# Audio tower layer on one core: Gram blocks masked and summed on VectorE, the square root issued behind the expert banks, the scaled rows stored transposed

## The chip, the cores and the metric

The kernel runs on one core of one Trainium2 chip. The metric is the device time of one execution in microseconds (us); lower is better. The core's engines are TensorE (PE in the rows, PEld for its weight loads), VectorE (DVE), ScalarE (ACT), GpSimd (POOL) and SyncE (SP), which only issues DMAs. Each engine runs its own queue in order and meets the others by semaphores.

## What is computed

Input `x` is (128, 64, 750). Windows of eight time steps are pooled by a softmax over scores `x . w`, which gives 94 tokens of 64 features for each of 128 batches. Then comes an attention block in which queries and keys are also orthonormalised by QR, and a routed feed-forward block, each behind a layer norm and added to its input.

```python
pooled = jnp.sum(xp * softmax(xp @ w + b, axis=2), axis=2)          # windows of 8 time steps
qkv = (x @ w_qkv.T + b_qkv).reshape(b, n, 3, h, hd).transpose(2, 0, 3, 1, 4)   # 8 heads of 8
qgr, _ = jnp.linalg.qr(q)
kgr, _ = jnp.linalg.qr(k)
attn_grass = jnp.einsum('bhnd,bhmd->bhnm', qgr, kgr) ** 2 * grassman_scale
dots = jnp.einsum('bhnd,bhmd->bhnm', q, k)
a = concat([dots * scale, dots ** 2 * riem_scale, attn_grass]), batch norm, conv_w over the 24 maps
out = softmax(a) @ v, projected; then h + ffn(layernorm(h)) with one of 16 experts per batch
```

All arithmetic that the change touches is in float32.

## The kernel before

Three stages run one after the other, each in a block of its own with a barrier between them. Setup of constants comes first (to 26 us in the profile).

**Pooling and projection** (`pool_project`). The 128 batches are 64 pairs. There are 32 steps `i`; each handles an even and an odd pair: TensorE spreads the pooling weights (L385), VectorE multiplies the even pair (`product`, L580), ScalarE copies the weights of the odd pair (L492) and GpSimd multiplies it (L549), and VectorE reduces both (`pooled`, L584). Every two steps one chunk of four pairs is ready. Chunk `c` is centred on TensorE (`centre`, L397, into the PSUM bank `ps_c`) in step 2c+3. In step 2c+4 come its variance (L403), the token rows (L414) and their way out through VectorE (`rows_out`, L609, into `tok`). In step 2c+5 TensorE forms the chunk's Gram matrices, 32 by 32 per four heads (`grams`, L426, again in `ps_c`), of which only the 8 by 8 blocks of each head with itself are wanted: ScalarE copies the bank (`grams_out`, L512, into `own`), and GpSimd masks and adds (`gram_sum`, L536 to L540, into `gram`). In the same step TensorE centres the next chunk into `ps_c`, so L397 first waits for `gram_out`. In steps 4 and 5 of every eight, for three of the four groups, VectorE, ScalarE and GpSimd also do the softmax of the next group (L566 to L575, L477 to L463).

**QR stage** (`orthogonalise`). VectorE eliminates the 8 by 8 Gram matrices of 16 query and key heads (`aug`, seven rounds at L783 to L794), with the unit matrix and the first eight token rows (`top`, turned by ScalarE at L741) carried along. It copies the diagonal (L797), ScalarE takes its square root (L751), VectorE refines it and scales rows into `head_rows` (L807), derives the signs of the QR factors in eight rounds (L811 to L819) and builds the matrix `m_sum`, which TensorE transposes (L885). Beside this, TensorE and ScalarE turn queries and keys (L856, L738) in two halves, and between the halves the experts' weights in ten banks (L871 to L877, copied out at L753). `ROOTS_AT = 7` puts the square root on ScalarE ahead of the copy of bank 7.

**Attention and feed-forward** (`attend`) follow, from 288 us to the end.

The order of work is written out by hand in the loops of each engine.

Of the kernel before, what the change touches and what calls it, by code (L numbers as in the profile page):

```python
# [24 lines left out]
NP = 96  # L25
# [7 lines left out]
CP = 4  # L33
# [254 lines left out]
def pool_project(nc, x, x_g, x_in, ps_score, tokens, gram, v_dram, qk_dram, top_dram, qk_rows, rows_in, k):  # L288
# [4 lines left out]
    with ExitStack() as ctx:  # L293
        names = ("lo_zero scores_done scores_out maxima shifted exps sums_done inv_done weights_done hi_done rest_done "
                 "mid_done mid_moved lo_done spread_done even_done even_pooled odd_out odd_done odd_pooled "
                 "ready cent_done squared kept var_done std_done rstd_done tok_done gram_done gram_out gram_owned gram_halved gram_summed")
        s = {n: ctx.enter_context(sem("p_" + n)) for n in names.split()}
        stored = [ctx.enter_context(sem(f"stored{a}")) for a in range(2)]
        drained = [ctx.enter_context(sem(f"drained{h}")) for h in range(2)]

# [17 lines left out]
        own = sb("own", [128, 2 * CP, 4, D])  # L318
# [18 lines left out]
        def _(sp):  # L337
# [6 lines left out]
            def store(c):  # L344
                a, batches = c % 2, slice(2 * CP * c, 2 * CP * (c + 1))
                for h in range(2):
                    sp.wait_ge(drained[h], c + 1)
# [22 lines left out]
        def _(pe):  # L370
# [47 lines left out]
            def grams(c):  # L418
                for h in range(2):
                    pe.wait_ge(drained[h], c + 1)  # L420
# [48 lines left out]
        def _(act):  # L469
# [46 lines left out]
            for i in range(STEPS + 4):  # L516
                c = chunk_at(i, 5)
                if c is not None:
                    grams_out(c)
                c = chunk_at(i, 4)  # L520
                if c is not None:
                    deviation(c)
                if i < STEPS:
                    odd_weights(i)
                c = chunk_at(i, 3)
# [7 lines left out]
        def _(pool):  # L533
            def gram_sum(c):
                pool.wait_ge(s["gram_out"], c + 1)
                pool.tensor_tensor(own[:], own[:], k["mask4"][:].unsqueeze(1).unsqueeze(3).broadcast_to([128, 2 * CP, 4, D]), ALU.mult).then_inc(s["gram_owned"], 1)  # L536
                pool.wait_ge(s["gram_owned"], c + 1)
                pool.tensor_tensor(own[:, :, 0:2], own[:, :, 0:2], own[:, :, 2:4], ALU.add).then_inc(s["gram_halved"], 1)
                pool.wait_ge(s["gram_halved"], c + 1)
                pool.tensor_tensor(gram[:, span(c, 2 * CP), :], own[:, :, 0, :], own[:, :, 1, :], ALU.add).then_inc(s["gram_summed"], 1)  # L540
# [4 lines left out]
            for i in range(STEPS + 4):  # L545
# [4 lines left out]
                c = chunk_at(i, 5)  # L550
                if c is not None:
# [990 lines left out]
```

## Time and profile before

| | us |
|---|---|
| median of 3 runs | 875.29 (874.01 to 878.48) |
| the profiled execution, whole | 875.29 |
| its span from first to last instruction | 873.4 |
| busy: TensorE matmul, VectorE, ScalarE, GpSimd | 765.1, 709.7, 452.7, 515.0 |
| mean granted TensorE clock | 0.941 of full speed |

Busy time is a sum over stages whose limits differ, so it only tells which engines are worth following. What sets a stage's end is read from who waits for whom, in order of time.

### The profile page before, as it was taken

What the parts mean: (1) busy time and instruction counts of PE and PEld (TensorE: products, weight loads), DVE (VectorE), ACT (ScalarE), POOL (GpSimd) and SP (SyncE); (2) the same over time, 40 slices, a digit from 0 to 9 for tenths busy, and PEclk for the clock granted to TensorE, in tenths of its full rate; (3) what the DMA queues carried; (4) which work ended last, traced back from release to release, by engine and by line L of the source; (5) the groups of instructions that cost most, each with busy time, mean ns of one, the idle gap of its engine ahead of it and who ended that gap; (6) DMA issues with size and microseconds to landing.
All of it is one profiled execution on the core that took longest, in us unless ns stands there. A gap on an engine that the chain in (4) does not pass through costs nothing.

```text
span 873.4 us, 39834 instructions
## 1 busy us (share of the span) xinstructions
PE 765.1 (88%) x16837; PEld 566.1 (65%) x16837; DVE 709.7 (81%) x1376; ACT 452.7 (52%) x943; POOL 515.0 (59%) x580
## 2 busy tenths in 40 slices
PE   3478898776695799999999999999999999799994
PEld 2245454444575577777777787777777877466663
DVE  4387878775598499999999999999999999767762
ACT  2362434322344365555565566655656556477773
POOL 3244444443000688888888888888888887222220
PEclk9798879878698699999999999999999999999998
DMA  8756662662580222222222222222222221011111
GB/s 291 294 170 199 201 193 65 131 129 59 156 146 2 63 65 67 65 71 67 73 64 65 65 64 64 64 66 66 73 73 65 64 64 45 1 24 30 28 29 33
DMA packets 89198, 77.63 MB, mean 89 GB/s; under 512 B 37145, under 2 KB 79708, under 8 KB 89052
## 3 DMA queue, kind: packets, MB, share of 16 engines
q1 hardware_dynamic: 88524, 73.83, 29.4%
q8 instruction: 131, 2.15, 1.0%
q10 hardware_dynamic: 528, 1.54, 0.5%
q14 instruction: 15, 0.12, 0.0%
HBM read 59.23 MB, written 13.04 MB: 83 GB/s over the span
## 4 chain that ended last, share of the span: by engine, by line
PE 50%; DVE 11%; issue 3%; ACT 1%; POOL 0%; POOLq 0%; ACTq 0%; DVEq 0%
PE ps_dot L1091 10%; PE ps_m L1115 8%; PE ps_a L1141 7%; PE ps_a L1133 7%; PE ps_a L1227 4%; DVE row_max_o L1351 3%; DVE row_max_e L1353 3%; PE ps_a L1104 3%; DVE row_max L1339 2%; DVE sums L1371 2%; PE ps_m L1077 2%; PE ps_a L1212 2%; PE ps_dot L1184 1%; PE ps_a L1235 1%; PE ps_m L1121 1%
## 5 line engine op out<-in xcount | busy, mean ns | idle before, releaser
L1270 ACT ACTIVATE sq<-ps_dot 128x376 f32<-128x376 f32 x384 | 165.2, 482 | 152.3 <-PE ps_dot L1091 144.3
L1091 PE MATMUL ps_dot<-q_st,k_blk 64*64 64x94 f32 x6144 | 170.5, 249 | 1.1 <-ACT sq L1270 0.8
L1091 PEld LDWEIGHTS ps_dot<-q_st,k_blk 64*64 64x64 f32 x6144 | 134.6, 134 | 53.0 <-issue 28.9
L1028 POOL TENSOR_TENSOR half<-prob 128x564 f32<-128x564 f32 x64 | 75.6, 1182 | 61.3 <-ACT prob L1265 61.3
L1013 POOL TENSOR_TENSOR v_blk<-v_rep,vmask 128x384 f32<-128x384 f32 x128 | 106.8, 856 | 7.1 <-PE ps_m L1121 5.2
L549 POOL TENSOR_TENSOR x_g<-x_g,w_odd 128x752 f32<-128x752 f32 x32 | 57.0, 1780 | 89.4 <-ACT w_odd L492 89.4
L1035 POOL TENSOR_TENSOR k_blk<-k_cm,hmask 128x768 f32<-128x768 f32 x64 | 96.8, 1513 | 1.8 <-PE ps_a L1133 1.8
L1037 POOL TENSOR_TENSOR k_mix<-k_cm,cols 128x768 f32<-128x768 f32 x64 | 96.9, 1514 | 0.0
L1339 DVE TENSOR_REDUCE row_max<-ps_a 128x94 f32<-128x564 f32 x128 | 89.4, 740 | 5.9 <-PE ps_a L1141 5.7
L1141 PE MATMUL ps_a<-sq,mix_w 64*32 64x282 f32 x2048 | 82.4, 406 | 0.3 <-ACT sq L1270 0.3
L1115 PE MATMUL ps_m<-prob,v_blk 128*64 128x94 f32 x1536 | 76.6, 248 | 1.1 <-ACT prob L1265 1.1
L1262 ACT ACTIVATE prob<-prob,head_const 128x564 f32<-128x564 f32 x64 | 49.1, 767 | 51.6 <-DVE prob L1361 51.6
L1133 PE MATMUL ps_a<-q_st,k_mix 64*64 64x94 f32 x3072 | 75.4, 243 | 0.5 <-DVE prob L1361 0.3
L1064 POOL COPY w_sel<-ffn_w 128x258 f32 x64 | 25.9, 404 | 77.9 <-DVE qk_rows L1427 52.3
L1115 PEld LDWEIGHTS ps_m<-prob,v_blk 128*64 128x64 f32 x1536 | 64.8, 136 | 8.7 <-ACT prob L1265 1.7
L385 PE MATMUL ps_spread<-parts,pair_sel 128*128 128x376 bf16 x256 | 60.4, 365 | 10.0 <-POOL parts L466 10.0
L1133 PEld LDWEIGHTS ps_a<-q_st,k_mix 64*64 64x64 f32 x3072 | 68.0, 134 | 1.1 <-issue 1.0
L1346 DVE TENSOR_TENSOR k_blk<-ps_m,hmask 128x768 f32<-128x768 f32 x64 | 61.3, 957 | 7.5 <-PE ps_dot L1091 4.9
L1371 DVE TENSOR_REDUCE sums<-half 128x94 f32<-128x282 f32 x128 | 60.0, 470 | 1.7 <-POOL half L1028 1.7
L1021 POOL TENSOR_TENSOR m_blk<-m_t,mask 128x128 f32<-128x128 f32 x64 | 26.0, 407 | 57.2 <-POOLq L678 57.2
L584 DVE TENSOR_REDUCE tokens<-x_g 128x94 f32<-128x752 f32 x64 | 57.9, 924 | 0.5 <-POOL x_g L549 0.5
L1141 PEld LDWEIGHTS ps_a<-sq,mix_w 64*32 64x32 f32 x2048 | 47.6, 106 | 9.1 <-ACT sq L1270 0.7
(221 smaller groups left out, 1440.2 us busy)
## 6 DMA issues: line engine op xcount, KB each, us to landing
v_rep<-v_rows SPq DMA_DIRECT2D x128, 192.0 KB, 3.1
x_g<-in_x_dram SPq DMA_DIRECT2D x15, 1500.0 KB, 7.8
qk_rows_kept<-tok SPq DMA_DIRECT2D x16, 384.0 KB
qk_rows<-qk_rows_kept SPq DMA_DIRECT2D x4, 1536.0 KB, 11.2
v_rows<-tok SPq DMA_DIRECT2D x16, 192.0 KB
q_st<-q_cm SPq DMA_DIRECT2D x64, 47.0 KB, 1.9
out_dram<-rows SPq DMA_DIRECT2D x16, 188.0 KB
x_g<-in_x_dram ACTq DMA_DIRECT2D x1, 1500.0 KB, 7.3
```

Of the source, the lines that this page charges most:

```text
L1013: vb = pool.tensor_tensor(v_blk[:, a, b].rearrange("p t (o d) -> p (t o) d", o=H), v_rep[:, a, b].rearrange("p (t o d) -> p (t o) d", o=H, ...
L1028: pool.tensor_tensor(half[:], prob[:, a, :, 0:3, :], prob[:, a, :, 3:6, :], ALU.add).then_inc(s["half_done"], 1)
L1035: pool.tensor_tensor(k_blk[:, a, :, 0], k_cm[:, span(i, 1), :].rearrange("p i (u m) -> p (i u) m", m=4).unsqueeze(2).broadcast_to([128, NT ...
L1037: pool.tensor_tensor(k_mix[:, a].rearrange("p t x o -> p (t x) o"), k_cm[:, span(i, 1), :].rearrange("p i m -> p (i m)").unsqueeze(2).broa ...
L1091: mm = pe.matmul(ps_dot[64 * v:64 * v + 64, (2 * g + b) % 3, N * c:N * c + N], k_blk[rows, a, SLOTS * (3 * v + g) + c].rearrange("p k h m ...
L1115: pe.matmul(ps_m[64 * b:64 * b + 64, AV_AT:AV_AT + N], v_blk[:, a, b, t, :], prob[:, a, b, t, :], start=(t == 0), stop=(t == NT - 1), skip ...
L1133: mm = pe.matmul(ps_a[half_of, BANK[b][t // 3], N * (t % 3):N * (t % 3) + N], k_mix[64 * b:64 * b + 64, a, t, 8 * w:8 * w + 8].rearrange(" ...
L1141: mm = pe.matmul(ps_a[32 * c:32 * c + 32, BANK[b][v], 0:3 * N], k["mix_w"][64 * v:64 * v + 64, :], sq[64 * v:64 * v + 64, b, c].rearrange( ...
L1270: act.activation(sq[:, b, :, g, :], ps_dot[:, (2 * g + b) % 3, 0:SLOTS * N].rearrange("p (c n) -> p c n", c=SLOTS), ACT.Square).then_inc(s ...
L1339: dve.tensor_reduce(top[:, b, :], bass.AP(ps_a[:].tensor, 1024 * b, [[4 * 512, 128], [1, N], [512, 2], [N, 3]]), AX.XY, ALU.max).then_inc( ...
L1346: dve.tensor_tensor(k_blk[:, a, :, 1], ps_m[:, KT_AT:KT_AT + NP].rearrange("p (u m) -> p u m", m=4).unsqueeze(2).broadcast_to([128, NT * S ...
L1371: dve.tensor_reduce(sums[:, b], half[:, b].rearrange("p t n -> p n t"), AX.X, ALU.add).then_inc(s["sums_done"], 1)
```

## The change

1. **Gram blocks.** ScalarE's copy and the three GpSimd steps are gone. VectorE multiplies the PSUM bank with the mask (`gram_own`) into `own`, now laid out with the four groups innermost, and reduces over them (`gram_sum`). `gram_own` stands between the two pooling reductions of the odd step, `gram_sum` behind the second. TensorE's `centre` waits for `gram_owned`.
2. **Square root.** It is issued on ScalarE behind all ten bank copies, no longer ahead of copy 7.
3. **Wait for the turned top rows.** `top_turned` is waited for ahead of the first elimination round, no longer inside it.
4. **Scaled rows.** `head_rows` holds each head's matrix transposed: the scaling reads `aug` across rows, and the factor is read down a column.
5. **A switch that is off.** `EVICT = ("dve", "dve")` would let ScalarE and GpSimd drain token rows (`scaled`, `bias`); as set, `biased` is `drained` and neither function issues anything.

```diff
@@ centre, on TensorE
-                    pe.wait_ge(s["gram_out"], c)
+                    pe.wait_ge(s["gram_owned"], c)
@@ ScalarE
-            def grams_out(c):
-                act.wait_ge(s["gram_done"], c + 1)
-                if c:
-                    act.wait_ge(s["gram_summed"], c)
-                act.activation(own[:].rearrange("p b g e -> p (b g e)"), ps_c[:, 0:256], ACT.Copy).then_inc(s["gram_out"], 1)
@@ GpSimd
-            def gram_sum(c):
-                pool.wait_ge(s["gram_out"], c + 1)
-                pool.tensor_tensor(own[:], own[:], k["mask4"][:].unsqueeze(1).unsqueeze(3).broadcast_to([128, 2 * CP, 4, D]), ALU.mult).then_inc(s["gram_owned"], 1)
-                pool.wait_ge(s["gram_owned"], c + 1)
-                pool.tensor_tensor(own[:, :, 0:2], own[:, :, 0:2], own[:, :, 2:4], ALU.add).then_inc(s["gram_halved"], 1)
-                pool.wait_ge(s["gram_halved"], c + 1)
-                pool.tensor_tensor(gram[:, span(c, 2 * CP), :], own[:, :, 0, :], own[:, :, 1, :], ALU.add).then_inc(s["gram_summed"], 1)
@@ VectorE
+            def gram_own(c):
+                dve.wait_ge(s["gram_done"], c + 1)
+                dve.tensor_tensor(own[:], ps_c[:, 0:256].rearrange("p (b g e) -> p b e g", g=4, e=D),
+                                  k["mask4"][:].unsqueeze(1).unsqueeze(1).broadcast_to([128, 2 * CP, D, 4]), ALU.mult).then_inc(s["gram_owned"], 1)
+
+            def gram_sum(c):
+                dve.wait_ge(s["gram_owned"], c + 1)
+                dve.tensor_reduce(gram[:, span(c, 2 * CP), :], own[:], AX.X, ALU.add)
@@ orthogonalise, ScalarE
             for n, (l, lo, hi) in enumerate(EXPERT_BANKS):
-                if n == ROOTS_AT:
-                    act.wait_ge(dve_step, DIAG_STEP)
-                    act.activation(rs[:], diag[:], ACT.Sqrt).then_inc(roots, 1)
                 act.wait_ge(experts_done, n + 1)
...
+            act.wait_ge(dve_step, DIAG_STEP)
+            act.activation(rs[:], diag[:], ACT.Sqrt).then_inc(roots, 1)
@@ orthogonalise, VectorE
+            dve.wait_ge(top_turned, 1)
             for j in range(D - 1):
...
-                    if j == 0 and product is prods_t:
-                        dve.wait_ge(top_turned, 1)
...
-            tt(rows[:], aug[:, :, :, 2 * D:3 * D], rs[:].unsqueeze(3).broadcast_to([128, KH, D, D]), ALU.mult)
+            tt(rows[:], aug[:, :, :, 2 * D:3 * D].rearrange("p k d n -> p k n d"), rs[:].unsqueeze(2).broadcast_to([128, KH, D, D]), ALU.mult)
...
-                tt(fac[:, :, 0:left], rows[:, :, j, j + 1:D], inv_piv[:].unsqueeze(2).broadcast_to([128, KH, left]), ALU.mult)
-                tt(prods[:, :, 0:left, 0:left], fac[:, :, 0:left].unsqueeze(2).broadcast_to([128, KH, left, left]),
-                   rows[:, :, j + 1:D, j].unsqueeze(3).broadcast_to([128, KH, left, left]), ALU.mult)
+                tt(fac[:, :, 0:left], rows[:, :, j + 1:D, j], inv_piv[:].unsqueeze(2).broadcast_to([128, KH, left]), ALU.mult)
+                tt(prods[:, :, 0:left, 0:left], fac[:, :, 0:left].unsqueeze(3).broadcast_to([128, KH, left, left]),
+                   rows[:, :, j, j + 1:D].unsqueeze(2).broadcast_to([128, KH, left, left]), ALU.mult)
```

VectorE's queue in a step that has a Gram and no softmax, before (L580 is `product`, L584 `pooled`, L597 the reciprocal of the deviation):

```order
L609 SCALAR_TENSOR_TENSOR tok<-ps_tok,j_rstd,bias_row 96x192 x3
L580 TENSOR_TENSOR x_g<-x_g,ps_spread 128x752 [waits p_spread_done]
L584 TENSOR_REDUCE tokens<-x_g 128x94 [waits p_odd_done]
L584 TENSOR_REDUCE tokens<-x_g 128x94 [waits p_even_done]
L580 TENSOR_TENSOR x_g<-x_g,ps_spread 128x752 [waits p_spread_done]
L597 RECIPROCAL j_rstd<-j_std 96x8 [waits drained1,drained0,p_std_done]
```

The same place now (the line numbers are those of the changed kernel):

```order
L618 SCALAR_TENSOR_TENSOR tok<-ps_tok,j_rstd,bias_row 96x192 x3
L589 TENSOR_TENSOR x_g<-x_g,ps_spread 128x752 [waits p_spread_done]
L593 TENSOR_REDUCE tokens<-x_g 128x94 [waits p_odd_done]
L625 TENSOR_TENSOR own<-ps_c,mask 128x256 [waits p_gram_done]
L593 TENSOR_REDUCE tokens<-x_g 128x94 [waits p_even_done]
L630 TENSOR_REDUCE gram<-own 128x64 [waits p_gram_owned]
L589 TENSOR_TENSOR x_g<-x_g,ps_spread 128x752 [waits p_spread_done]
L606 RECIPROCAL j_rstd<-j_std 96x8 [waits drained1,drained0,p_std_done]
```

The masked product and the reduction have come between and behind the two pooling reductions.

ScalarE's queue in the QR stage, before, around the bank copies (`ffn_w`) and the root (`rs`):

```order
L738 ACTIVATE k_cm<-ps_turn 128x4x16x6 [waits qk_done]
L753 ACTIVATE ffn_w<-ps_turn 128x128 [waits experts_done] x2
L753 ACTIVATE ffn_w<-ps_turn 128x4x128 [waits experts_done] x5
L751 ACTIVATE rs<-diag 128x128 [waits dve_step]
L753 ACTIVATE ffn_w<-ps_turn 128x4x128 [waits experts_done] x3
L738 ACTIVATE q_cm<-ps_turn 128x384 [waits qk_done]
```

And now:

```order
L766 ACTIVATE k_cm<-ps_turn 128x4x16x6 [waits qk_done]
L778 ACTIVATE ffn_w<-ps_turn 128x128 [waits experts_done] x2
L778 ACTIVATE ffn_w<-ps_turn 128x4x128 [waits experts_done] x8
L781 ACTIVATE rs<-diag 128x128 [waits dve_step]
L766 ACTIVATE q_cm<-ps_turn 128x384 [waits qk_done]
```

The root has moved behind three more bank copies.

## Rows read from the trace of the kernel before

**Rows 1.** Stretches: length, busy us (instructions) per engine, PEclk, DMA share, GB/s.
```profile
26.00:228.00 202.00, 150.50 (x2080) 86.44 (x2080) 142.72 (x277) 73.70 (x136) 86.74 (x89) 0.84 0.54 151
228.00:288.00 60.00, 44.50 (x626) 39.16 (x626) 50.71 (x119) 26.98 (x48) 1.26 (x11) 0.84 0.46 100
```

**Rows 2.** Waits, 40 to 228 us: who waited for whom, total us, times, longest.
```profile
PE ps_c L397 <- ACT own L512: 2.2, 4, 0.6
```

**Rows 3.** Timeline of chunk 10: start, length, engine, line, operation [idle before <- releaser].
```profile
170.50 0.92 DVE L580 TENSOR_TENSOR x_g<-x_g,ps_spread 128x752 f32<-128x752 f32 x1
170.68 0.75 PE L426 MATMUL ps_c<-tok 94*32 94x32 f32 x64 [1.59 <-issue]
171.35 1.77 DVE L584 TENSOR_REDUCE tokens<-x_g 128x94 f32<-128x752 f32 x2
...
172.02 0.87 PE L397 MATMUL ps_c<-tokens,cent_w 128*128 128x384 f32 x2
...
173.56 0.94 DVE L580 TENSOR_TENSOR x_g<-x_g,ps_spread 128x752 f32<-128x752 f32 x1 [0.45 <-PE ps_spread L385]
...
175.02 0.20 DVE L597 RECIPROCAL j_rstd<-j_std 96x8 f32<-96x8 f32 x1 [0.52 <-ACT j_std L506]
```

**Rows 4.** Timeline: Gram start and centring of chunk 6, Gram starts of 11, 12 and 14.
```profile
126.04 0.75 PE L426 MATMUL ps_c<-tok 94*32 94x32 f32 x64 [1.13 <-issue]
...
128.24 0.91 PE L397 MATMUL ps_c<-tokens,cent_w 128*128 128x384 f32 x2
...
180.33 1.08 PE L426 MATMUL ps_c<-tok 94*32 94x32 f32 x64 [1.59 <-issue]
...
192.79 0.75 PE L426 MATMUL ps_c<-tok 94*32 94x32 f32 x64 [1.45 <-issue]
...
211.38 1.08 PE L426 MATMUL ps_c<-tok 94*32 94x32 f32 x64 [1.64 <-issue]
```

**Rows 5.** One line's instructions: duration ns min/median/max, first and last start us, forms.
```profile
L1351 DVE TENSOR_REDUCE row_max_o<-ps_a x64: 409/421/422, 301.1 to 745.4; 94x16 f32<-94x256 f32 x64
...
L839 DVE COPY m_t<-ps_turn x4: 607/616/618, 284.1 to 286.0; 64x256 f32<-64x256 f32 x4
```

**Rows 6.** Timeline of chunk 4, a round with softmax.
```profile
104.24 1.76 DVE L584 TENSOR_REDUCE tokens<-x_g 128x94 f32<-128x752 f32 x2
...
104.57 1.62 PE L397 MATMUL ps_c<-tokens,cent_w 128*128 128x384 f32 x2 [0.53 <-ACT own L512]
...
107.97 0.52 ACT L455 ACTIVATE parts<-soft 64x376 bf16<-64x376 f32 x1 [0.88 <-DVE soft L575]
...
110.10 0.20 DVE L597 RECIPROCAL j_rstd<-j_std 96x8 f32<-96x8 f32 x1 [1.31 <-ACT j_std L506]
```

**Rows 7.** Timeline of the QR stage, ScalarE, VectorE and TensorE.
```profile
232.99 2.04 ACT L741 ACTIVATE aug<-top 128x1024 f32<-128x1024 f32 x1 [8.05 <-DMA top<-top_rows]
...
255.34 0.32 DVE L797 COPY diag<-aug 128x128 f32<-128x128 f32 x1
...
256.60 0.30 ACT L751 ACTIVATE rs<-diag 128x128 f32<-128x128 f32 x1
...
257.00 0.95 DVE L800 RECIPROCAL rs<-rs 128x128 f32<-128x128 f32 x1 [1.34 <-ACT rs L751]
...
261.36 0.60 ACT L753 ACTIVATE ffn_w<-ps_turn 128x512 f32<-128x512 f32 x1 [1.15 <-PE ps_turn L877]
...
282.86 1.97 PE L885 MATMUL ps_turn<-ident,m_sum 128*128 128x128 f32 x8 [10.06 <-DVE m_sum L833]
```

**Rows 8.** VectorE groups by shape: count, busy us, mean ns, idle before.
```profile
L773 DVE TENSOR_TENSOR head_rows<-aug,rs 128x1024 f32<-128x1024 f32 x1 | 1.2, 1224 | 0.0
...
L773 DVE TENSOR_TENSOR prods<-fac,head_rows 128x256 f32<-128x256 f32 x1 | 0.4, 424 | 0.0
...
L773 DVE TENSOR_TENSOR fac<-aug,inv_piv 128x112 f32<-128x112 f32 x1 | 0.4, 369 | 0.0
...
L773 DVE TENSOR_TENSOR fac<-head_rows,inv_piv 128x112 f32<-128x112 f32 x1 | 0.3, 276 | 0.0
```

More of the change, by code:

```diff
@@ L295, in pool_project @@
                  "mid_done mid_moved lo_done spread_done even_done even_pooled odd_out odd_done odd_pooled "
[L296 removed]
+                 "ready cent_done squared kept var_done std_done rstd_done tok_done gram_done gram_owned")
         s = {n: ctx.enter_context(sem("p_" + n)) for n in names.split()}
@@ L299, in pool_project @@
         drained = [ctx.enter_context(sem(f"drained{h}")) for h in range(2)]
+        biased = [drained[h] if EVICT[h] == "dve" else ctx.enter_context(sem(f"biased{h}")) for h in range(2)]
         def sb(name, shape, dt=F32):
@@ L317, in pool_project @@
         tok = sb("tok", [NP, 2, CP, 2, 192])
-        own = sb("own", [128, 2 * CP, 4, D])
+        own = sb("own", [128, 2 * CP, D, 4])
         ps_spread = ctx.enter_context(nc.psum_tensor("ps_spread", [128, 4, 512], F32))
@@ L346, in store @@
                 for h in range(2):
-                    sp.wait_ge(drained[h], c + 1)
+                    sp.wait_ge(biased[h], c + 1)
                 rows = tok[:, a].rearrange("p r b f -> p (r b) f")
@@ L419, in grams @@
                 for h in range(2):
-                    pe.wait_ge(drained[h], c + 1)
+                    pe.wait_ge(biased[h], c + 1)
                 pe.wait_ge(s["std_done"], c + 1)
@@ L506, in deviation, with scaled @@
                 act.activation(std[:], ps_c[0:NP, W:W + 2 * CP], ACT.Sqrt, bias=k["ln_eps"][0:NP, 0:1]).then_inc(s["std_done"], 1)
-            def grams_out(c):
-                act.wait_ge(s["gram_done"], c + 1)
-                if c:
-                    act.wait_ge(s["gram_summed"], c)
-                act.activation(own[:].rearrange("p b g e -> p (b g e)"), ps_c[:, 0:256], ACT.Copy).then_inc(s["gram_out"], 1)
+            def scaled(c, h):
+                a = c % 2
+                if h == 0:
+                    act.wait_ge(s["rstd_done"], c + 1)
+                if c >= 2:
+                    act.wait_ge(stored[a], 48 * (c // 2))
+                    act.wait_ge(s["gram_done"], c - 1)
+                act.wait_ge(s["tok_done"], 2 * c + h + 1)
+                for e in range(2):
+                    for b in range(2):
+                        r = 2 * h + e
+                        out = act.activation(tok[:, a, r, b, :], ps_tok[:, b, 192 * e:192 * e + 192], ACT.Copy,
+                                             scale=rstd[:, a, 2 * r + b:2 * r + b + 1])
+                out.then_inc(drained[h], 1)
             for part in range(4):
@@ L522, in _ @@
                     deviation(c)
+                    if EVICT[0] == "act":
+                        scaled(c, 0)
                 if i < STEPS:
                     odd_weights(i)
+                if c is not None and EVICT[1] == "act":
+                    scaled(c, 1)
                 c = chunk_at(i, 3)
@@ L533, in _, with bias @@
         def _(pool):
[L534 to L540 removed]
+            def bias(c, h):
+                rows = tok[:, c % 2, 2 * h:2 * h + 2].rearrange("p r b f -> p (r b) f")
+                pool.wait_ge(drained[h], c + 1)
+                pool.tensor_tensor(rows, rows, k["bias_row"][:, 0:1, :].broadcast_to([NP, 4, 192]), ALU.add).then_inc(biased[h], 1)
             pool.memset(parts[64:128, :, 1, :], 0.0).then_inc(s["lo_zero"], 1)
@@ L549, in _ @@
                     pool.tensor_tensor(odd, odd, w_odd[:, i % 2, :], ALU.mult).then_inc(s["odd_done"], 1)
-                c = chunk_at(i, 5)
-                if c is not None:
-                    gram_sum(c)
+                c = chunk_at(i, 4)
+                for h in range(2):
+                    if c is not None and EVICT[h] == "act":
+                        bias(c, h)
                 if i < STEPS - HP and i % HP == 5:
@@ L621, in _ @@
                     inverse(c)
-                    rows_out(c, 0)
+                    if EVICT[0] == "dve":
+                        rows_out(c, 0)
                 if 1 <= i <= STEPS:
                     pooled(i - 1, 1)
+                c = chunk_at(i, 5)
+                if c is not None:
+                    gram_own(c)
                 c = chunk_at(i, 2)
@@ L629, in _ @@
                     pooled(i, 0)
+                c = chunk_at(i, 5)
+                if c is not None:
+                    gram_sum(c)
                 c = chunk_at(i, 4)
-                if c is not None:
+                if c is not None and EVICT[1] == "dve":
                     rows_out(c, 1)
```

5 lines of the change are left out of this document (1 added, 4 removed).

## Prediction

> **What bounds the kernel now.** I began with busy time by stage [rows 1]. The stages are pooling with projection (26 to 228 us), the QR stage (228 to 288) and attention with the feed-forward net (to the end). The diff touches only the first two. In pooling no engine is full: VectorE 142.7 of 202 us, TensorE 150.5. It is a ring of hand-overs, so I read it as one. In the QR stage VectorE is busy 50.7 of 60 us and does one dependent step after another, so it is the path.
>
> The list of waits [rows 2] says what the Gram hand-over costs today: the centring matmul L397 waited for ScalarE's copy L512 only four times, 2.2 us in all. So the route that is removed is hardly a bottleneck.
>
> Then one round of the ring, chunk 10 [rows 3]. When VectorE has drained the chunk's last token rows, TensorE starts the Gram matmuls (170.68). VectorE has already begun the next even product (170.50) and then does two pooling reductions, from 171.35, which take 1.77 together, so that the second starts at about 172.2. TensorE centres the next chunk at 172.02, 1.34 us after the Gram start; ScalarE squares, TensorE sums, VectorE takes the reciprocal at 175.02 and the next Gram starts at 180.33. VectorE idles 0.45 and 0.52 us in this round, so what is late at the centring matmul is late at the end. Rounds that carry score matmuls, or run at the lower clock, centre later by themselves: the centring matmul leaves 2.20 us after the Gram start in chunk 6 [rows 4] and 2.24 at the lower clock. Of all 15 chunks that have a next one, the gap, worked out like these two, is about 1.34 in chunks 10, 12 and 13; 1.88 in 3 and 7; 2.20 to 2.24 in 1, 2, 5, 6, 9 and 11; 1.67 in 14 (no pooling left there); 2.03 in 0, 4 and 8, the rounds with the softmax of the next group, which are a case of their own.
>
> **Gram sums move to VectorE.** Removed per chunk: ScalarE's copy and three GpSimd steps, none of which ends a wait elsewhere but for the 2.2 us above. Added per chunk, on VectorE: a masked product from PSUM of 256 elements, between the two pooling reductions, and a reduction of 256 elements behind the second. TensorE's centring matmul now waits for the product, and all that stands behind it in TensorE's queue (the next even spread, the variance and the token rows) waits with it.
>
> Price of one: the product reads PSUM with a stride of eight floats. The nearest row is L1351, a VectorE reduction of 256 elements from PSUM with that same stride, 0.421 us [rows 5]; a plain product of 256 elements takes 0.424 [rows 8]. I take 0.42. The upper bound is the other strided copy of 256 elements from PSUM, L839, at 0.616 [rows 5]; the lower end is the plain row less its own spread, 0.41, so next to nothing can be gained here. The Trainium skill (Advanced Engine Details and Errata, PSUM Cachelines) says that PSUM is read in 8-byte lines and that patterns that are not contiguous slow matmuls; L1351 shows no such loss for VectorE. By that rule the product would sit at the upper end.
>
> Outside the softmax rounds the product starts where the second reduction started, 1.52 us after the Gram start, ends 0.42 later, and the hand-over needs 0.1 (the root ends at 256.90, its reader starts at 257.00 [rows 7]): centring can start 2.04 after the Gram start. So it is held 0.70 in chunks 10, 12 and 13 (2.1 us together), 0.16 in 3 and 7 (0.3), and not at all where it already left at 2.20 or later. In chunk 14 VectorE is free and starts when ScalarE did: 0. Sum 2.4. VectorE's other new step, the reduction, hides: in chunk 10 VectorE would be through at about 173.8, and the next even product, for which it waited 0.45 us until 173.56 [rows 3], moves with the centring matmul to 174.26. At the end of the stage nothing waits for the Gram: the last rows are stored first and the stage ends on their DMA.
>
> In a softmax round [rows 6] VectorE itself is the path: it reduces from 104.24, does the softmax steps, ScalarE's copy can start at 107.97, then loads the square-root table, and VectorE's reciprocal follows at 110.10. Two more steps in front cost about 0.35 each in succession (0.42 less the overlap of neighbours, some 0.07 in these rows), 0.7 per round. The centring matmul is held by 1.04 there (104.57 to 105.61), which is covered by the same softmax chain in chunks 0 and 8 and not quite in chunk 4, at the lower clock: 0.97. Sum 0.70 + 0.97 + 0.70 = 2.4.
>
> **Roots behind all expert banks.** Before, the diagonal is ready at about 255.66 (255.34 + 0.32), the ScalarE root runs at 256.60 between the copies of bank 6 and bank 7, and VectorE goes on at 257.00 [rows 7]. Now the root stands behind the last bank copy, which begins at 261.36 and lets its follower start 0.50 later (its 0.60 less the overlap of neighbours). These copies follow TensorE's pace of 1.75 us per bank, which nothing here moves: three banks, 261.86 for 256.60. VectorE idles and everything behind it, the second half of the QR stage up to the transposes at 282.86, comes 5.3 us later. Nothing covers it: TensorE had waited 10 us for VectorE there.
>
> **The earlier wait for the turned top rows.** ScalarE's turn ends at 235.03 (232.99 + 2.04) [rows 7], and the first elimination step, which began at 234.07, now waits for it: 1.0 us. It is hidden, since the diagonal is then ready at 256.7 and the root stands at 261.86; were the root in its old place this would cost about 0.8.
>
> **Transposed rows.** The scaled rows are now read with a stride of 24 floats: 1024 elements, 1.224 us before. The same stride stands in the elimination factor: 0.369 us for 112 elements against 0.276 read in sequence [rows 8], 0.83 ns more per element, so 0.9 more here. The seven factors of the sign stage now read with a stride of eight floats; I price them as the seven strided pairs, 0.38 together (the first pair differs by 0.093). The products only swap which operand is repeated: 0. Sum 1.3, between 0 and 2 (at L839's 0.19 us more per 256 elements the first term would be 0.8, at double the measured excess 1.7). The Trainium skill (Advanced Engine Details and Errata, SBUF Cachelines) puts a penalty on accesses that each fall on another 16-byte line; the factor rows agree.
>
> **Sum.** 2.4 + 2.4 + 5.3 + 1.3 = 11.4 us. The profiled execution took 875.29 (span 873.4) and is the median itself: **886.7 us**. The rest of the program is unchanged and moves as a block.
>
> **Rivals.**
> 1. The lower TensorE clock takes more of the pooling stage. It fell in chunk 11 and the round to the next Gram took 12.46 us (180.33 to 192.79) against 9.65 (170.68 to 180.33) [rows 3, 4]. Holding the centring matmul thins TensorE's work in just the rounds that are short now. If chunks 12 and 13 (rounds of 9.65 and 8.94) ran like 11, they would cost 2.8 and 3.5, less the 0.7 each that is counted: 4.9, so 891.6. For it: the clock falls several times here. Against: in chunks 12 and 13 it stayed high although TensorE idled 1.45 and 1.59 us before the Gram matmuls (the first in [rows 4]).
> 2. The strided reads are dearer than I took: product and rows at the upper bounds, 1.6 and 0.7 more: 889.0. This is what the page on cachelines would give. Against: L1351.
> 3. The Gram move costs nothing, because the centring matmul would leave later anyway, as it does in nine of 15 rounds: 5.3 + 1.3, so 881.9. Against: chunks 10, 12, 13 and the softmax rounds.
> 4. Not slower, at or under 879.7 us. One mechanism: the ring's new rhythm keeps the clock up where it fell before. Chunk 11 would give back 2.8, the last round (Gram at 211.38 [rows 4], the last one 12.04 later) about 3.4, the sum of what its seven TensorE groups take above full clock, and the Gram transposes that open the QR stage at half clock 2. That is 8.2 of 11.4: 878.5. It decides only if all three stretches change, and nothing in the diff gives TensorE more work.
> 5. The edit doesn't do what it says: the root might wait for the diagonal alone if the queue could pass over copies. Queues run in order; 2 in 100.
>
> **Chances.** Forecast 0.60; rival 1 0.14, rival 2 0.13, rival 3 0.08, rival 4 0.03, rival 5 0.02 (881.4). Range 882.2 to 891.2, which covers the forecast, rival 2 and the nearer half of rivals 1 and 3. A measurement of this kernel tells about 0.5% from no change, 870.9 to 879.7: slower 0.96, same 0.03, faster 0.01.
>
> **What would show it.** The root on ScalarE directly behind the tenth bank copy and VectorE idle some 5.5 us before its reciprocal; the masked product at 0.42 us; the centring matmul waiting for it in chunks 10, 12 and 13; reciprocals of softmax rounds 0.7 later against their Gram; the row scaling at 2.1 us. Wrong would be: a masked product over 0.6, more than five stretches at half clock, or a VectorE idle time before the root under 4 us.

## The result, and the profile after

| | before | after |
|---|---|---|
| median, us | 874.65 (873.36 to 878.48, 4 runs) | 888.87 (887.52 to 890.45, 4 runs) |
| ratio of the times | | 1.0155, 95% interval [1.0119, 1.0193] |
| the profiled execution, whole / its span | 875.29 / 873.4 | 884.84 / 883.0 |
| mean granted clock of the profiled execution | 0.941 | 0.937 |

The change makes the kernel 14.2 us slower; 886.7 was forecast. The profiled execution is not among the four runs of the median, and lies under all of them.

Some words are used throughout. A round is the time from one chunk's Gram start to the next one's. The granted clock of TensorE has two levels: full clock is 1.00 in the views (2.4 GHz), half clock is 0.50 (1.2 GHz), and a value between is a stretch that has some of each.

The two stages that it touches, as stretches of the changed kernel (length, busy us and instructions of PE, PEld, DVE, ACT, POOL, granted clock, DMA share, GB/s), beside [rows 1]:

```profile
26.00:230.00 204.00, 149.05 (x2080) 84.76 (x2080) 152.45 (x308) 68.27 (x120) 64.68 (x41) 0.85 0.53 149
230.00:292.00 62.00, 42.33 (x617) 37.39 (x618) 50.04 (x115) 27.00 (x48) 0.44 (x8) 0.83 0.44 97
```

GpSimd lost 22 us of work in pooling, ScalarE 5, VectorE gained almost 10, and the stage did not get shorter. The list of waits, 40 to 228 us, has a new row in place of [rows 2]:

```profile
PE ps_c L398 <- DVE own L625: 8.3, 9, 1.6
```

The centring matmul waited four times for 2.2 us; now nine times for 8.3. Line numbers moved: the even product is L589, the pooling reduction L593, the Grams L427, the centring L398. Chunk 10 in the timeline of the changed kernel (start, length; in brackets the idle time before and what ended it), to be read beside [rows 3]:

```profile
171.40 0.75 PE L427 MATMUL ps_c<-tok 94*32 94x32 f32 x64 [1.59 <-issue]
172.06 0.92 DVE L593 TENSOR_REDUCE tokens<-x_g 128x94 f32<-128x752 f32 x1
172.91 0.41 DVE L625 TENSOR_TENSOR own<-ps_c,mask 128x256 f32<-128x256 f32 x1
173.24 0.92 DVE L593 TENSOR_REDUCE tokens<-x_g 128x94 f32<-128x752 f32 x1
...
173.47 0.88 PE L398 MATMUL ps_c<-tokens,cent_w 128*128 128x384 f32 x2 [0.57 <-DVE own L625]
174.08 0.40 DVE L630 TENSOR_REDUCE gram<-own 128x64 f32<-128x256 f32 x1
...
175.02 0.94 DVE L589 TENSOR_TENSOR x_g<-x_g,ps_spread 128x752 f32<-128x752 f32 x1 [0.54 <-PE ps_spread L386]
176.49 0.20 DVE L606 RECIPROCAL j_rstd<-j_std 96x8 f32<-96x8 f32 x1 [0.53 <-ACT j_std L507]
...
181.79 0.40 PE L427 MATMUL ps_c<-tok 94*32 94x32 f32 x25 [1.59 <-issue]
```

The Grams end at about 172.1, but VectorE is in a pooling reduction and masks them only at 172.91; the centring starts 2.07 us after the Gram start (1.34 before, 2.04 forecast). All that follows is as far apart as before, so the next Gram comes after 10.39 us, not 9.65.

The chain of the other stage, in the timeline of the changed kernel, beside [rows 7]:

```profile
234.99 2.02 ACT L769 ACTIVATE aug<-top 128x1024 f32<-128x1024 f32 x1 [15.30 <-DMA top<-top_rows]
237.11 0.25 DVE L811 RECIPROCAL inv_piv<-aug 128x16 f32<-128x16 f32 x1 [0.75 <-ACT aug L769]
...
258.39 0.32 DVE L823 COPY diag<-aug 128x128 f32<-128x128 f32 x1
...
263.35 0.60 ACT L778 ACTIVATE ffn_w<-ps_turn 128x512 f32<-128x512 f32 x1 [1.16 <-PE ps_turn L903]
263.85 0.30 ACT L781 ACTIVATE rs<-diag 128x128 f32<-128x128 f32 x1
...
264.25 0.95 DVE L826 RECIPROCAL rs<-rs 128x128 f32<-128x128 f32 x1 [5.54 <-ACT rs L781]
...
266.48 2.71 DVE L800 TENSOR_TENSOR head_rows<-aug,rs 128x1024 f32<-128x1024 f32 x1
...
291.89 0.47 PE L911 MATMUL ps_turn<-ident,m_sum 128*128 128x128 f32 x1 [17.10 <-DVE m_sum L859]
```

The diagonal is ready at 258.71, the root waits in ScalarE's queue for the tenth bank copy, and VectorE idles 5.54 us. From the start of the turn of `top` to the reciprocal of the root it is 29.26 us (before 257.00 - 232.99 = 24.01): 5.25 more. From there to the output transposes 27.64 (before 25.86): 1.78 more.

**How far a single time can be trusted.** The same kernel's time goes with its mean granted clock: the kernel before ran 65 times beside the experiments, from 869.38 us (clock 0.950) to 880.91 (0.939). A straight line through time against clock, with one slope for all kernels of this study, gives 4.7 us per 0.01 of clock; single runs of the kernel before scatter about the line by 1.4 us (standard deviation). Read at 0.940 for all (mean, with its standard error):

| kernel | runs | mean clock | time at clock 0.940 | over before |
|---|---|---|---|---|
| before | 65 | 0.9406 | 875.3 (0.2) | |
| changed, first comparison | 4 | 0.9318 | 885.1 (0.2) | 9.8 |
| changed, once more | 6 | 0.9370 | 885.2 (0.3) | 9.9 |
| Gram move alone | 7 | 0.9376 | 880.1 (0.6) | 4.8 |
| root alone | 12 | 0.9399 | 879.2 (0.4) | 3.9 |
| transposed rows alone | 12 | 0.9435 | 876.6 (0.5) | 1.3 |
| top wait alone | 12 | 0.9415 | 875.7 (0.2) | 0.4 |
| root, rows and top wait | 12 | 0.9407 | 880.8 (0.4) | 5.5 |

So 14.2 is about 10 us at equal clock and 4 us of a lower clock in those four runs. Part of the lower clock goes with the change. The five kernels that mask the Grams on VectorE have a mean clock of 0.9368 (0.0008) over 42 runs, the four kernels that only edit the QR stage 0.9414 (0.0008) over 48, and the kernel before 0.9406 (0.0005). On each of the three chips of the experiments the first group lies below the kernel before. The difference of 0.004 is worth about 2 us by the line, and the column at equal clock leaves it out. The held centring alone is not the cause, since a version below without that hold has 0.9362 over 12 runs. What is the cause stays open.

### The profile page after: what moved, and what is told of

Same layout as the page of the kernel before. It is cut to its first block, busy times and chain, and to the rows that moved or that the text cites. A ratio compares the mean times of both kernels' runs of the same rounds, so it can differ in the third digit from the quotient of the medians.

```text
span 883.0 us, 39788 instructions
## 1 busy us (share of the span) xinstructions
PE 765.8 (87%) x16837; PEld 565.1 (64%) x16837; DVE 721.0 (82%) x1408; ACT 447.0 (51%) x927; POOL 492.6 (56%) x532
## 4 chain that ended last, share of the span: by engine, by line
PE 51%; DVE 10%; issue 3%; ACT 1%; POOL 0%; POOLq 0%; ACTq 0%; DVEq 0%
PE ps_dot L1116 10%; PE ps_m L1140 8%; PE ps_a L1166 7%; PE ps_a L1158 7%; PE ps_a L1252 4%; DVE row_max_o L1376 3%; DVE row_max_e L1378 3%; PE ps_a L1129 3%; DVE row_max L1364 2%; PE ps_m L1102 2%; PE ps_a L1237 2%; DVE sums L1396 2%; PE ps_dot L1209 1%; PE ps_a L1260 1%; PE ps_dot L1227 1%
## 5 line engine op out<-in xcount | busy, mean ns | idle before, releaser
L386 PE MATMUL ps_spread<-parts,pair_sel 128*128 128x376 bf16 x256 | 58.4, 356 | 10.0 <-POOL parts L467 10.0
L493 ACT ACTIVATE w_odd<-ps_spread 128x752 f32<-128x752 f32 x32 | 25.5, 797 | 80.8 <-PE ps_spread L386 80.6
L593 DVE TENSOR_REDUCE tokens<-x_g 128x94 f32<-128x752 f32 x64 | 59.0, 925 | 0.6 <-POOL x_g L557 0.4
```

## The experiments

**The four parts, each alone.** `gram_only` is the Gram move without the rest. `root_only`:

```diff
-                if n == ROOTS_AT:
-                    act.wait_ge(dve_step, DIAG_STEP)
-                    act.activation(rs[:], diag[:], ACT.Sqrt).then_inc(roots, 1)
...
+            act.wait_ge(dve_step, DIAG_STEP)
+            act.activation(rs[:], diag[:], ACT.Sqrt).then_inc(roots, 1)
             for c in range(NCH // 2, NCH):
                 queries_keys(c, c % 2)
```

`rows_only`, in the scaling and in the factor:

```diff
-            tt(rows[:], aug[:, :, :, 2 * D:3 * D], rs[:].unsqueeze(3).broadcast_to([128, KH, D, D]), ALU.mult)
+            tt(rows[:], aug[:, :, :, 2 * D:3 * D].rearrange("p k d n -> p k n d"), rs[:].unsqueeze(2).broadcast_to([128, KH, D, D]), ALU.mult)
...
-                tt(fac[:, :, 0:left], rows[:, :, j, j + 1:D], inv_piv[:].unsqueeze(2).broadcast_to([128, KH, left]), ALU.mult)
+                tt(fac[:, :, 0:left], rows[:, :, j + 1:D, j], inv_piv[:].unsqueeze(2).broadcast_to([128, KH, left]), ALU.mult)
```

`top_only`:

```diff
+            dve.wait_ge(top_turned, 1)
             for j in range(D - 1):
...
-                    if j == 0 and product is prods_t:
-                        dve.wait_ge(top_turned, 1)
```

> Only the Gram masking and summing moves to VectorE; the QR stage is as before. Theory by holds: the centring matmul starts 2.07 us after the Gram start outside softmax rounds and 3.1 in them, which adds 4.8 us to the pooling stage at an equal clock. Theory by clock: the held matmul thins TensorE's work, the lower clock takes more of the stage, and the median difference is more than the sum of holds, 6 to 8 us. Rival that the Gram move is free: 0 to 1 us.

> Only the square root moves behind the tenth bank copy. Theory: VectorE's reciprocal starts 5.26 us later against the start of ScalarE's turn of the top rows, and the time rises by 5.3 us with nothing else moved. Rival that ScalarE and TensorE shift with it: under 4 us.

> Only the scaled rows are stored transposed. Theory from the changed kernel's trace: the scaling takes 2.7 us for 1.22 and the seven factors 1.88 for 1.59, 1.8 us together. The forecast's price was 1.3. Rival: the products slow too, which would give over 3 us.

> Only the wait for the turned top rows moves ahead of the first elimination round, with the square root in its old place. Theory: the elimination starts 1.0 us later; the root, which stood ready to run 0.9 us after the diagonal, is the next thing late, so only 0.1 to 0.2 us reach VectorE's reciprocal. The forecast had said about 0.8 here. Rival: the full 1.0 us.

Measured, against the kernel before at 875.39: Gram move 880.01, 1.0063 [1.0037, 1.0089]; root 879.59, 1.0034 [1.0011, 1.0057]; rows 874.51, 0.9998 [0.9972, 1.0023]; top wait 875.06, 0.9998 [0.9973, 1.0024]. The interval of the Gram move, 3.2 to 7.8 us, covers both of its theories; at equal clock it is 4.8, as by holds. The times are less sharp than the traces. With the root alone:

```profile
255.05 0.32 DVE L796 COPY diag<-aug 128x128 f32<-128x128 f32 x1
...
261.59 0.30 ACT L753 ACTIVATE rs<-diag 128x128 f32<-128x128 f32 x1
...
261.99 0.95 DVE L799 RECIPROCAL rs<-rs 128x128 f32<-128x128 f32 x1 [6.63 <-ACT rs L753]
```

The turn started at 232.74, so 29.25 us to the reciprocal, 5.24 over before: the forecast term. The times show less than this trace: 3.0 us by the ratio, at most 5.0 by its interval, and 3.9 (0.4) at equal clock. What gives the rest back is open. With the rows alone the scaling shows the same 2.71 us as in the changed kernel, and it is 27.65 from the reciprocal to the transposes. With the top wait alone:

```profile
229.84 2.03 ACT L741 ACTIVATE aug<-top 128x1024 f32<-128x1024 f32 x1 [8.21 <-DMA top<-top_rows]
...
231.97 0.25 DVE L784 RECIPROCAL inv_piv<-aug 128x16 f32<-128x16 f32 x1 [1.21 <-ACT aug L741]
...
253.59 0.31 ACT L751 ACTIVATE rs<-diag 128x128 f32<-128x128 f32 x1
...
254.00 0.95 DVE L799 RECIPROCAL rs<-rs 128x128 f32<-128x128 f32 x1 [0.45 <-ACT rs L751]
```

24.16 us from turn to reciprocal, 0.15 over before: VectorE starts about 1 us late, but the root had been standing behind a bank copy for 0.94 us and now stands behind none.

**Do the parts add?** The changed kernel again, and its three edits to the QR stage together.

> The changed kernel once more, beside three others on this chip. Its first comparison gave 1.0155 [1.0119, 1.0193], 13.6 us; the parts alone gave 0.63% (Gram move) and 0.34% (root), the transposed rows and the top half's wait 0.00%, which sum to 1.0097, some 8.5 us; the waits counted in the traces sum to 11.5 us. Theory A (the parts add, and what lies over the count is the clock that the runs happened to get): between 1.010 and 1.014 here, and a run's time goes with its mean granted clock. Rival B (the edits together cost more than apart): 1.015 or more again, at a clock like that of the kernel before.

> The kernel before with the three edits of the orthogonalising stage together (root behind the bank copies, transposed rows, the top half's wait up front), pooling stage untouched. In the trace: from the start of the first turn copy of the augmented matrix to the reciprocal of the root 29.2 to 29.4 us (before 24.0), from there to the first output transposes 27.6 (before 25.9), together 7.0 us more. Theory A (the parts add): 882 us, 1.008 to 1.009. Rival (the transposed rows cost nothing in the end, as their own timed comparison of 0.9998 suggests, because queries and keys are late anyway): 5.3 us, 1.006.

Measured: changed 887.03 (883.07 to 890.64), 1.0139 [1.0094, 1.0183]; the three edits 879.89, 1.0067 [1.0041, 1.0094]. The interval of the changed kernel covers both theories, so the ratio alone does not decide. At equal clock 4.8 + 5.5 = 10.3 against 9.9: the parts add, theory A. The trace of the three edits missed its forecast in one place:

```profile
227.65 2.05 ACT L741 ACTIVATE aug<-top 128x1024 f32<-128x1024 f32 x1 [8.10 <-DMA top<-top_rows]
...
251.07 0.32 DVE L795 COPY diag<-aug 128x128 f32<-128x128 f32 x1
...
258.17 0.30 ACT L753 ACTIVATE rs<-diag 128x128 f32<-128x128 f32 x1
258.57 0.95 DVE L798 RECIPROCAL rs<-rs 128x128 f32<-128x128 f32 x1 [7.18 <-ACT rs L753]
```

30.92 us from turn to reciprocal, not 29.2 to 29.4. The last bank copy ended 29.0 us after the turn began in the changed kernel and 30.6 here (257.68 + 0.60). The copies keep the timetable of TensorE's transposes of queries and keys, not VectorE's. Here the granted clock was already 0.98 from 226 to 230 us; TensorE then waited 1.68 us for ScalarE's copy of `k_cm`, and from 234 to 238 us, in the middle of these transposes, the clock was 0.70, where the changed kernel has 1.00 in the same place. So the price of standing behind the copies differs from run to run; here VectorE waited 7.18 us.

Its pooling stage is that of the kernel before, and in chunks 5 and 9 to 12 the clock stayed full (0.99 or 1.00). Its Gram starts tell what the old rounds take there: 9.70 in chunk 5 and 9.69, 9.64, 9.64, 9.65 in chunks 9 to 12. I use them below. Chunk 13 is another case. It also took 9.65 here, but at a clock of 0.81; in the trace before it took 8.94 at 0.94. Pooling ends there, so one of the two pooling reductions that stand ahead of the second token rows in other rounds is gone.

**Is it VectorE's queue position or its amount of work?** The Gram move with the masking ahead of the first reduction.

```diff
-                if 1 <= i <= STEPS:
-                    pooled(i - 1, 1)
                 c = chunk_at(i, 5)
                 if c is not None:
                     gram_own(c)
+                if 1 <= i <= STEPS:
+                    pooled(i - 1, 1)
```

> The change's Gram move alone, with VectorE's masking of the Grams put ahead of the first pooling reduction of its round instead of behind it. Theory (the centring matmul waits for VectorE's queue position): the centring starts about 1.4 to 1.5 us after the Gram start (2.07 with the move as it stands, about 1.34 before), full-clock rounds go back from 10.39 to 9.65 to 9.75 us, the rounds with softmax pieces lose about 0.7 of their 13.4; the whole comes to about 877.5 us, 2 to 3 below the Gram move alone. Rival (what the round waits for is the length of VectorE's own chain, 0.8 us more work a round): rounds stay at 10.3 to 10.4 and the time at 880.

Measured: 876.29 (871.98 to 879.80), 1.0021 [0.9993, 1.0048]; 874.4 (0.3) at clock 0.940, where before has 875.3, with a mean clock of 0.9362. Its timeline of chunk 10:

```profile
170.18 0.75 PE L427 MATMUL ps_c<-tok 94*32 94x32 f32 x64 [1.59 <-issue]
170.86 0.81 PE L386 MATMUL ps_spread<-parts,pair_sel 128*128 128x376 bf16 x4
170.97 0.42 DVE L625 TENSOR_TENSOR own<-ps_c,mask 128x256 f32<-128x256 f32 x1
171.31 1.77 DVE L593 TENSOR_REDUCE tokens<-x_g 128x94 f32<-128x752 f32 x2
171.54 0.88 PE L398 MATMUL ps_c<-tokens,cent_w 128*128 128x384 f32 x2
```

The centring is back at 1.36 with no wait, and the rounds at full clock take 9.68 to 9.74. VectorE does the same work as in the changed kernel (133.7 us busy from the first Gram to the last, 133.2 there). The rival falls: position, not amount. Softmax rounds take 12.69.

**The same from the other side.** The changed kernel with the Grams in spare columns of the token rows' banks, so that the centring need not wait for their readout.

```diff
-        ps_tok = ctx.enter_context(nc.psum_tensor("ps_tok", [NP, 2, 512], F32))
+        ps_tok = ctx.enter_context(nc.psum_tensor("ps_tok", [128, 2, 512], F32))
@@ centre
-                    pe.wait_ge(s["gram_owned"], c)
@@ rows, h == 0
                     pe.wait_ge(drained[1], c)
+                    pe.wait_ge(s["gram_owned"], c)
@@ grams
-                            mm = pe.matmul(ps_c[32 * j:32 * j + 32, 64 * r + 32 * b:64 * r + 32 * b + 32], part, part,
+                            mm = pe.matmul(ps_tok[32 * j:32 * j + 32, b, 384 + 32 * r:416 + 32 * r], part, part,
```

> The changed kernel with the Grams written into spare columns (384 to 511) of the two banks of the token rows instead of the bank of the centring; the centring then waits for no readout of the Grams, the first rows of the next chunk do (some 4 us later). VectorE's masking becomes two instructions of 128 columns. It computes the same. Theory (the pooling stage pays because the centring waits for VectorE's queue position): the centring starts 1.3 to 1.4 us after the Gram start again at full clock, those rounds take about 9.65 to 9.8 instead of 10.39, the three rounds with softmax pieces lose 0 to 0.7, and the time falls by 3 to 5 us to about 882 to 884. Rival (VectorE's longer list of work sets the round): rounds stay near 10.4 and the time near 887.

Measured: 884.20 (882.10 to 886.87), 1.0100 [1.0065, 1.0134]. The rounds are 9.63 and 9.75 at full clock, and the centring starts at 1.34:

```profile
171.18 0.75 PE L427 MATMUL ps_tok<-tok 94*32 94x32 f32 x64 [1.58 <-issue]
...
172.52 0.81 PE L397 MATMUL ps_c<-tokens,cent_w 128*128 128x384 f32 x2
...
180.81 1.08 PE L427 MATMUL ps_tok<-tok 94*32 94x32 f32 x64 [1.58 <-issue]
```

The mechanism is as expected in the rounds, but the times do not show the gain clear of noise: 2.8 us by the medians, 1.5 at equal clock, and the two intervals overlap; the masking first gave 5.7 at equal clock. The trace tells where the gain goes. From the first Gram to the last it takes 165.38 us, 4.1 less than the changed kernel. From the turn to the reciprocal it takes 30.93, 1.7 more, as with the three edits: the last bank copy ends 30.6 us after the turn began, and the clock was 0.57 from 238 to 242 us. Behind the output transposes it takes another 1.6 more, which I did not follow.

**Does the idle TensorE lower the clock?** The changed kernel with eight idle-filling matmuls ahead of the Grams.

```diff
+                pe.wait_ge(s["std_done"], c + 1)
+                for _ in range(8):
+                    pe.matmul(ps_c[:, 256:384], k["pair_sel"][:, 0, 0, :], k["pair_sel"][:, 1, 0, :], start=True, stop=True)
```

> The changed kernel with eight extra 128x128 bf16 matmuls into unused columns of the same bank in every chunk, between the standard deviation and the Grams, where TensorE otherwise stands idle until both halves of the token rows are drained. It computes the same. Theory (the added idle time of TensorE is what lets the clock fall, and that is the excess of the measured 13.6 us over the 11.5 counted): mean granted clock above the changed kernel's 0.933, the stretches at half clock in the pooling stage fewer, and 2 to 8 us less. Rival 1 (the clock falls on other grounds): the same clock and the same time, within 0.5 us, as the matmuls lie in a wait. Rival 2: they delay the Grams, 0.3 us a chunk, some 5 us more.

Measured: 887.51 (884.63 to 891.18), 1.0156 [1.0113, 1.0199], mean clock 0.9383 against 0.9370 without. The eight take 0.61 us and TensorE's wait before the Grams shrinks from 1.59 to 1.14, and the rounds of chunks 9 to 12 take 10.38 or 10.39, so they lie in the wait (rival 2 falls). The mean clock and the time do not move beyond noise; at equal clock the time is 887.1 (0.5), 1.9 over the changed kernel. One sign of the theory did come: in this trace the granted clock from the first Gram to the last is 0.90, against 0.86 and 0.85 in the two traces of the changed kernel. Yet the stretch takes 169.26 us against 169.45 and 170.75. So filling this much of the idle time gains nothing, which is rival 1 for the time. One trace does not show whether it helps the clock in that stretch.

**Versions that beat both.** If position in VectorE's queue sets the round, the same holds for what already stood there before the change: in the trace with the three edits the second token rows are ready at 174.72, and VectorE takes them at 175.57, behind a pooling reduction. Two reorderings of the kernel before:

```diff
@@ VectorE
-                if i < STEPS:
-                    pooled(i, 0)
                 c = chunk_at(i, 4)
                 if c is not None:
                     rows_out(c, 1)
+                if i < STEPS:
+                    pooled(i, 0)
@@
-ROOTS_AT = 7
+ROOTS_AT = 6
```

The second version adds the spare columns of the experiment above to it, with ScalarE's readout (`gram_out`) in the place of VectorE's.

> The kernel before with two reorderings: VectorE drains the second half of the token rows ahead of the pooling reduction of the even image rows (0.92 us) instead of behind it, and ScalarE takes the root ahead of the seventh bank copy instead of the eighth. The trace of the orthogonalising comparison shows the second rows ready at 174.72 and their drain starting at 175.57. Theory (what stands ahead of the chain's link in VectorE's queue sets the round): Gram start to Gram start falls from 9.65 to 8.8 to 9.1 us at full clock, 15 rounds give 6 to 12 us, the root 0.9: about 864 to 869. Rival 1 (the reduction that now comes behind delays VectorE's next product, and the round is VectorE's total of some 9 us of work): 9.3 to 9.6 us a round, 870 to 874. Rival 2 (lower clock eats it, since TensorE works less): granted clock below 0.93 and no gain.

> As the kernel with the second rows drained first and the root at the seventh copy, plus the Grams in the spare columns of the token rows' banks, so that the centring waits for no readout. At full clock TensorE reaches the centring at 1.33 to 1.36 us after the Gram start with or without that wait (before, and with the masking first), so at full clock the bank gives nothing: within 1 us of its neighbour. Where TensorE runs at half clock (2.2 us to the centring) it gives nothing either. Rival (the readout on ScalarE, 0.38 us at 0.79 after the Gram start, was what set 1.33): 0.1 to 0.4 us a round, 2 to 5 us.

Measured: 863.15 (860.59 to 868.67), 0.9855 [0.9816, 0.9894]; with the other bank as well 864.48 (863.78 to 867.09), 0.9879 [0.9841, 0.9917]. The first one's timeline:

```profile
172.87 0.92 DVE L584 TENSOR_REDUCE tokens<-x_g 128x94 f32<-128x752 f32 x1
173.00 0.90 PE L414 MATMUL ps_tok<-w_tok,j_xc 64*96 64x192 f32 x8 [0.84 <-DVE tok L609]
...
174.04 1.39 DVE L609 SCALAR_TENSOR_TENSOR tok<-ps_tok,j_rstd,bias_row 96x192 f32<-96x192 f32 x4
175.35 0.92 DVE L584 TENSOR_REDUCE tokens<-x_g 128x94 f32<-128x752 f32 x1
175.53 0.75 PE L426 MATMUL ps_c<-tok 94*32 94x32 f32 x64 [0.89 <-issue]
```

The rows are ready at 173.90 and drained from 174.04; the reduction follows, while the Grams run. Full-clock rounds take 8.95 instead of 9.65, about what chunk 13, the round without that reduction, took in the old order (8.94). Chunks 1, 2 and 3 take 9.19, 10.24 and 9.92; in the old order 2 and 3 take 10.93 and 10.62, and no trace has chunk 1 at full clock. The softmax rounds get longer, 13.2 to 13.3 for 12.5, as the reduction still stands ahead of the softmax steps there. The root goes from 0.94 to 0.03 us behind the diagonal (246.45 + 0.32, then 246.80). At equal clock it is 867.6 (0.2), 7.7 below before, for both reorderings together; they were not timed apart. Another 4 come from a mean clock of 0.948 in these six runs; the six with the other bank have 0.951, the kernel before on the same chip 0.940. The other bank gives nothing: the centring starts at 1.33 with or without it, and at equal clock that version is 870.0 (0.2), 2.4 slower than its neighbour.

## Why the prediction came out as it did

**The mechanisms held.** The masked product takes 0.41 (0.42 forecast), the sum 0.40; the centring waits for the product at 2.07 (2.04); the root costs 5.25 (5.3) in this trace and 5.24 alone, and 6.9 in two others in which the clock fell again before the bank copies, whose timetable the forecast took as fixed; the top wait is hidden behind it. The trace of the changed kernel has five stretches at half clock up to 230 us, not more. The forecast adds up to 11.4 us; the profiled execution is 9.6 up on 875.29: 7.0 in the QR stage (6.6 forecast), 2.9 from the first Gram to the last (4.8 forecast) and -0.3 in all the rest. At equal clock the change costs 9.8 to 9.9.

**Luck in the pooling term.** The 2.9 is mostly a draw of the clock. Chunks 1, 5 and 11 took 11.67, 11.03 and 12.46 in the trace before, with stretches at half clock, and 10.45, 10.45 and 10.39 at full clock after; chunk 13 went the other way, 8.94 and then 11.08. Over five traces with the old pooling stage, from the first Gram to the last takes 161.9 to 166.6 us, 164.1 in the mean; over four with the masking behind the reduction 169.3 to 170.8, 169.7 in the mean: 5.6 more. The forecast of 4.8 lies near this, and the Gram move alone costs just 4.8 at equal clock. That is partly luck: the holds that the forecast put at nothing are real at full clock, while a round with a stretch at half clock pays less for its hold (chunk 1 took 11.67 before at a clock of 0.81 and 11.84 after at 0.79, when the changed kernel ran again). The softmax term is the same kind of hit: 2.4 was forecast and 2.2 measured, from three terms that were each wrong.

Four steps missed.

**"Not at all where it already left at 2.20 or later."** For chunks 1, 5, 9 and 11 this took the gap of 2.24 in one trace for a property of the round. There TensorE ran at half clock. At full clock these rounds take 9.70 (chunk 5), 9.69 (chunk 9) and 9.64 (chunk 11) with the old order, and 10.45 (chunk 5), 10.39 (chunk 9, in the trace of the Gram move alone) and 10.39 (chunk 11) with the Grams on VectorE. So they are held 0.7 to 0.75 too whenever the clock is high, and the term of 2.4 covers the trace it was read from but not other runs. Chunk 1 takes 10.45 after, but no trace has it at full clock before. The rule for chunks 3 and 7 (0.16 forecast; 10.60 to 10.77 measured) and 2 and 6 (0; 10.93 both times) was right, because those rounds carry score matmuls at either clock.

**"Two more steps in front cost about 0.35 each", 0.70 + 0.97 + 0.70.** Measured 13.43, 13.47 and 12.69 against 12.47: 0.96, 1.00 and 0.22. Two things were missed. First, the added 0.7 is partly paid back. Chunk 4 before:

```profile
106.93 0.61 POOL L536 TENSOR_TENSOR own<-own,mask 128x256 f32<-128x256 f32 x1
106.97 0.97 DVE L575 TENSOR_TENSOR soft<-soft,stat 64x376 f32<-64x376 f32 x1
107.62 0.64 POOL L538 TENSOR_TENSOR own<-own 128x128 f32<-128x128 f32 x1
```

and chunk 0 after:

```profile
59.38 1.62 PE L398 MATMUL ps_c<-tokens,cent_w 128*128 128x384 f32 x2 [1.60 <-DVE own L625]
...
61.37 0.54 DVE L584 TENSOR_TENSOR soft<-soft,stat 64x376 f32<-64x376 f32 x1
62.05 1.36 PE L404 MATMUL ps_c<-mean_w,j_sq 128*96 128x2 f32 x8
...
63.34 1.60 PE L415 MATMUL ps_tok<-w_tok,j_xc 64*96 64x192 f32 x8
...
65.05 1.06 DVE L618 SCALAR_TENSOR_TENSOR tok<-ps_tok,j_rstd,bias_row 96x192 f32<-96x192 f32 x3 [0.78 <-PE ps_tok L415]
```

The two added instructions put 0.66 in front of the softmax steps (from the first pooling reduction to the softmax step behind both: 104.24 to 105.93 before, 57.98 to 60.33 after). The softmax product took 0.97 with GpSimd's Gram steps beside it and takes 0.54 without: 0.66 - 0.43 leaves 0.23, and 0.22 is what a softmax round costs when TensorE is at full clock. Second, the centring is held until 3.09 after the Gram start, and when TensorE is at half clock there, the path goes through it instead (variance 1.36, rows 1.60 us, VectorE waits 0.78 for them): nearly 1 us. The granted clock from 60 to 68 and from 104 to 112 us was 0.50, from 150 to 158 it was 1.00.

**Transposed rows, 0.9 + 0.38.** The factors took 0.28 more (0.38 forecast). The scaling took 2.71 where 2.1 was forecast: 1.49 more, 1.45 ns for each of 1024 elements. The rate of 0.83 ns came from the factor row, 112 elements at the same stride, and does not carry over to the long one. The stated upper end, 2, held the 1.78 that the trace shows; the timed price is 1.3 (0.5) at equal clock.

**"Were the root in its old place this would cost about 0.8."** Alone it costs 0.15. The slack of 0.94 between the diagonal and the root was in the rows; the late start simply used it up, and the aside left it out.

**Rivals.** Rival 2, at 889.0, is nearest to the first comparison, 888.87, and that is luck: its dear product did not come (0.41), only its dear rows did (1.78 of the 2.0). The 4 us above the waits in those runs go with the clock. Rival 1 shows in one of its two rounds: chunk 12 took 10.39, but chunk 13 went from 8.94 at a clock of 0.94 to 11.08 at 0.65, 2.1 more, where it had priced 3.5. Since chunks 1, 5 and 11 went the other way, it does not show in the sum of this trace. Rival 3, a free Gram move, is what the masking in first place gives. Rivals 4 and 5 did not occur.

## What to carry to other kernels

- When work moves to another engine, its duration matters less than what stands ahead of it in that engine's queue: 0.41 us of masking cost about 5 us a kernel behind a reduction and next to nothing ahead of it, and one reduction moved behind the link of the chain that it delayed took 0.7 us out of each full-clock round.
- A gap read from one trace holds for the clock it ran at. Look for the same round at the other clock level before pricing a hold at zero.
- A slack that hides one edit is one number: a late start, an early root and a bank copy all draw on it.

## What the runs showed of the hardware

**VectorE and GpSimd slow each other.** The softmax product (64 x 376, two inputs in SBUF) took 0.97 us started 0.04 after a GpSimd product, 0.54 with GpSimd idle, in the same place of a softmax round; the product of the same shape at L568, with GpSimd idle, took 0.54 in the trace before too. GpSimd's next step took 0.64, against 0.46 in rounds without it. The Trainium skill (SBUF — State Buffer, Who interferes with whom) says that only the port pair shared by the two engines contends, and as an exclusive lock; the trace agrees in part: VectorE's product is longer by 0.43, while 0.57 of GpSimd's step was left when it began. No run here took one of the two away alone.

**A long strided read on VectorE.** 1024 floats read 24 apart took 2.71 us, in sequence 1.22. The second operand of this product also changed, from a repeated value to one read along; the products of the sign stage swap the same two forms, and the one of 784 elements took 0.98 us before and after. From PSUM, 256 floats read eight apart with a mask took 0.41, no more than a plain product of that size [rows 8].
